# Expert blocks moved earlier, scatters regrouped, and sixteen padding copies merged into two

### What does this kernel compute?

```python
# attention: q, k, v = x @ qkv_w.T, rotated by position; 16 heads of 16
attn = einsum('bhqd,bhkd->bhqk', q, k) * SCALE + alibi
w = softmax(attn, axis=-1)
x = layernorm(x + (w @ v).reshape(B, N, C) @ proj_w.T + proj_b)
# experts: E = 8, K = 2, hidden width 128
shared = silu(X @ sW1 + sb1) @ sW2 + sb2
activation = sqrt(softplus(X @ routing_W.T + expert_bias))
top_vals, top_idx = top_k(activation, 2)
combine = sum(one_hot(top_idx, E) * top_vals[..., None], axis=-2)
routed = sum over e of combine[:, e] * (silu(X @ rW1[e] + rb1[e]) @ rW2[e] + rb2[e])
x = layernorm(X + shared + routed)
```

### What was edited?

Three things change. The sixth scatter of each batch moves from step 84 to 86 and the seventh from 89 to 87; the last stays at 89. The blocks of the first group start 90 instead of 96 steps into its last batch's schedule, those of the second 92 instead of 97 at a spacing of 2.0 instead of 1.8 steps. The padding of `d_x`, 8 copies of 256 KB for each of its two buffers, sent in pairs 8 steps apart, becomes one transfer of 2 MB for each buffer, both at step 43, in which each 1 KB row is written to all eight regions; the wait ahead of a group's first block asks for 32 instead of 256.

```diff
--- before.py
+++ after.py
@@ -53,7 +53,7 @@
 RANK = 77
 PLACE = 77
 TABLE = (77, 78, 79, 80, 81, 82)
-SCATTER = (78, 79, 81, 83, 84, 84, 89, 89)
+SCATTER = (78, 79, 81, 83, 84, 86, 87, 89)
 UP = (76, 77)
 GATE = 85
 DOWN = (99, 101)
@@ -71,7 +71,7 @@
 
 
 GROUPS = (6, 6, 2)
-BLOCKS_AT = ((96, 4.0, 25, 252, 4.0), (97, 1.8, 27, 148, 2.0), (104, 1.25, 15, 128, 3.0))
+BLOCKS_AT = ((90, 4.0, 25, 252, 4.0), (92, 2.0, 27, 148, 2.0), (104, 1.25, 15, 128, 3.0))
 FINALS_AT = ((278, 12.4, 6, 356, 13), (158, 7, 6, 214, 7), (138, 4, 2, 300, 6))
 
 
@@ -527,7 +527,7 @@
             if j == 0:
                 e.wait_ge(s_tab, g + 1)
                 e.wait_ge(rows_w, 16 * 8 * (LAST_OF[g] + 1))
-                e.wait_ge(pad_w, 32 * E)
+                e.wait_ge(pad_w, 32)
             row = e.value_load(tab[0:1, g, j:j + 1], min_val=0, max_val=E * REGION - ROWS)
             wrow = e.value_load(tab[0:1, g, JMAX + j:JMAX + j + 1], min_val=0, max_val=(E - 1) * 128)
             if q >= NX:
@@ -613,10 +613,11 @@
                     e.dma_start(d_rb.rearrange("(x r) c -> r x c", r=128)[k], bias2[1 + k]).then_inc(rb_w, 16)
                 e.wait_ge(rb_w, 32)
                 e.dma_start(sb2[0:2, :], d_rb[E * 128:E * 128 + 2, :]).then_inc(rb_in, 16)
-            if 0 <= s - PADS < 8 * E and (s - PADS) % 8 == 0:
-                r0 = (s - PADS) // 8 * REGION
+            if s == PADS:
                 for i in range(2):
-                    e.dma_start(d_x[i][r0:r0 + ROWS], A["x"][0, 0:ROWS]).then_inc(pad_w, 16)
+                    e.dma_start(d_x[i].rearrange("(x r) c -> r x c", x=E)[0:ROWS],
+                                A["x"][0, 0:ROWS].rearrange("r (x c) -> r x c", x=1).broadcast_to([ROWS, E, C])
+                                ).then_inc(pad_w, 16)
             for q in LOAD_BLOCKS.get(s, ()):
                 load_block(q)
             for i in range(4):
```

### What did one profiled run look like?

How to read it: one execution, slowest core, us unless ns; L and a number is a source line. 1 busy time by engine, 2 the same in 40 slices (tenths; PEclk the granted TensorE clock), 3 DMA queues, 4 the chain that set the end, 5 groups by cost and what they waited for, 6 DMA issues and landing times.

```text
span 1530.5 us, 34124 instructions
## 1 busy us (share of the span) xinstructions
PE 1395.3 (91%) x11166; PEld 754.7 (49%) x11166; DVE 1148.3 (75%) x2632; ACT 1018.6 (67%) x1742; POOL 719.5 (47%) x654
## 2 busy tenths in 40 slices
PE   7889999999999989999999999998899898887877
PEld 4434444444444434555555545454456464445555
DVE  7777778788888887777776778778876586644677
ACT  1467667677767767777777776776577587665434
POOL 2434373645555444644525453725566443545441
PEclk8899999999999999999999999999899899999899
DMA  7434453434443334555656453445468677468542
GB/s 208 142 95 128 138 159 108 138 115 134 121 124 125 108 122 137 174 182 160 191 161 190 128 153 106 153 149 168 154 220 261 192 223 243 128 186 296 186 138 83
DMA packets 172778, 242.07 MB, mean 158 GB/s; under 512 B 58248, under 2 KB 91103, under 8 KB 172351
## 3 DMA queue, kind: packets, MB, share of 16 engines
q1 hardware_dynamic: 142170, 181.18, 39.0%
q0 software_dynamic: 10752, 29.37, 5.9%
q10 hardware_dynamic: 19684, 29.33, 5.5%
HBM read 152.53 MB, written 91.44 MB: 159 GB/s over the span
## 4 chain that ended last, share of the span: by engine, by line
PE 59%; DVE 13%; SPq 9%; issue 6%; DMA 5%; POOL 4%; ACT 2%; another core or an unknown queue 0%; ACTq 0%; POOLq 0%; DVEq 0%
PE pS L674 13%; PE pV L729 12%; PE pG L753 5%; PE pS L682 5%; DVE negm L990 4%; PE pG L762 3%; PE pG L775 3%; PE pG L856 3%; PE pG L864 3%; PE pG L837 2%; DMA d_rec<-scr 2%; PE pG L848 2%; DMA rb<-d_rec 2%; PE pT L698 1%; PE pT L706 1%
## 5 line engine op out<-in xcount | busy, mean ns | idle before, releaser
L990 DVE TENSOR_REDUCE negm<-pS 128x1 f32<-128x512 f32 x1024 | 658.1, 682 | 221.1 <-PE pS L674 180.6
L1438 ACT ACTIVATE ee<-pT,slp 128x512 f32<-128x512 f32 x1024 | 649.7, 684 | 213.5 <-PE pT L698 167.3
L674 PE MATMUL pS<-ka,qa 62*128 62x512 f32 x1024 | 397.4, 455 | 2.5 <-ACT ee L1438 1.3
L698 PE MATMUL pT<-qa,ka 64*128 64x512 f32 x1024 | 395.3, 453 | 0.0
L682 PEld LDWEIGHTS pS<-mAB,tri 64*128 64x128 bf16 x2048 | 117.6, 96 | 428.8 <-issue 405.1
L682 PE MATMUL pS<-mAB,tri 64*128 64x64 bf16 x2048 | 237.6, 197 | 68.5 <-DVE negm L990 39.9
L729 PE MATMUL pV<-ee,vv 128*32 128x512 f32 (+1 forms) x2048 | 286.4, 632 | 0.0
L706 PE MATMUL pT<-mAB,tri 64*128 64x64 bf16 x2048 | 237.0, 196 | 4.8 <-ACT ee L1438 4.8
L1622 POOL TENSOR_TENSOR raw<-raw,rope 128x512 f32<-128x512 f32 x61 | 77.9, 1277 | 252.6 <-DVE sh L1027 252.5
L674 PEld LDWEIGHTS pS<-ka,qa 62*128 62x128 f32 x1024 | 173.3, 192 | 30.9 <-DVE negm L990 17.4
L698 PEld LDWEIGHTS pT<-qa,ka 64*128 64x128 f32 x1024 | 172.7, 191 | 0.0
(11 more groups left out here) (203 smaller groups left out, 2256.0 us busy)
## 6 DMA issues: line engine op xcount, KB each, us to landing
d_part<-parts SPq DMA_DIRECT2D x63, 512.0 KB, 2.8
qa<-d_part SPq DMA_DIRECT2D x378, 64.0 KB
wb<-in_wb SPq DMA_DIRECT2D x77, 256.5 KB
xg<-d_x SPq DMA_DIRECT2D x77, 256.0 KB
d_y<-yb ACTq DMA_DIRECT2D x77, 256.0 KB
ka<-d_part SPq DMA_DIRECT2D x128, 128.0 KB
xT<-in_xT SPq DMA_DIRECT2D x16, 512.0 KB
ka<-d_part SPq DMA_DIRECT2D x128, 64.0 KB
```

What stands on the lines that cost most here:

```text
L674: last = e.matmul(pS[:, k, :], qa[g % 4][r, i, t * 128:t * 128 + 128].bitcast(F32R), ka[g % 4][r, i, :].bitcast(F32R), start=(k == 1), sto ...
L698: last = e.matmul(pT[:, k, :], ka[g % 4][r, i, kt * 128:kt * 128 + 128].bitcast(F32R), qa[g % 4][r, i, :].bitcast(F32R), start=(k == 1), s ...
L990: e.tensor_reduce(negm[:, g % 2, j, t + k:t + k + 1], pS[:, k, :], AX, ALU.max, negate=True).then_inc(s_max, 1)
L1438: e.activation(ee[:, k, d % 7, :], pT[:, k, :], ACT.Exp, scale=slp[:, 6, h:h + 1]).then_inc(s_exp, 1)
```

### How long did it take before?

| what | value |
| --- | --- |
| time, median of 3 runs | 1526.31 us (1525.26 to 1532.3) |
| profiled execution | 1532.3 us, span 1530.5 us, granted clock 0.964 |
| PE busy | 1395.3 us (91%) |
| DVE busy | 1148.3 us (75%) |
| ACT busy | 1018.6 us (67%) |
| POOL busy | 719.5 us (47%) |
| moved by all queues | 242.07 MB, mean 158 GB/s |
| chain that ended last | PE 59%, DVE 13%, SPq 9%, issue 6%, DMA 5% |
| padding copies (L619) | 16 issues from 114.2 to 239.1 us, median 592 ns each |

### What did the forecast say?

The prediction took TensorE to set the pace in the attention phase, most of the span. Its terms, +5.5 - 1 + 1.5 - 2 = +4 us, gave 1530 us, range 1519 to 1543.

### What happened to the run time?

Change in run time: +1.1%.

| what | before | after |
| --- | --- | --- |
| time, median | 1526.45 us (1524.77 to 1532.3, 6 runs) | 1540.94 us (1537.17 to 1551.62, 6 runs) |
| ratio | | 1.0111, 95% interval 1.0084 to 1.014 |
| profiled execution | 1532.3 us, span 1530.5 us | 1537.53 us, span 1535.7 us |
| granted clock | 0.964 | 0.966 |
| PE, DVE, ACT, POOL busy, us | 1395.3, 1148.3, 1018.6, 719.5 | 1392.6, 1136.1, 1018.0, 720.3 |

The change costs 1.1%; the medians lie 14.5 us apart. The ratio on record is not the quotient of the two medians (1.0095), so where the two differ the text gives both: 1.0111 stands for about 17 us. The changed kernel's 25 executions on record have a median of 1543.11 us.

The account below looks back on a forecast made before the run.

Parts of the forecast that it names:

- the padding burst: Query and key loads for step 48 queue behind 4.2 MB sent at step 43; TensorE waits 4 to 7 us once.
- padding issues saved: Seven later pairs of padding copies vanish, 1.25 us of issue each, mostly hidden; 1 us credited.
- a stop of SyncE's at the borders between groups: At step 247 SyncE stops some 7 us for the last scatter; 0 to 2 us reach TensorE, at two borders.
- idle time filled: Earlier blocks, and the second group's wider spacing, fill a little idle time: 1 to 3 us back.
- TensorE sets the pace and only waits move: In the attention phase, most of the span, TensorE sets the pace; its work stays the same, only waits move.

### Why was the prediction right or wrong?

The prediction was 1530 us, a loss of about 4 us, as the sum of four terms: +5.5 for the padding burst, -1 for padding issues saved, +1.5 for a stop of SyncE's at the borders between groups, -2 for idle time filled. The kernel went to 1540.94 us against 1526.45, inside the range of 1519 to 1543 but 10.9 us above the forecast, a loss of 1.1% (0.8 to 1.4), over three times the one forecast.

**The main cause is the first group's start, 90 instead of 96 steps into its last batch.** With that one number changed alone the kernel took 1542.48 us against 1525.26. It costs twice: SyncE, which issues the transfers in program order, stops for a scatter that comes later in the schedule, and the loads of the group's first 25 blocks fall on bad places in SyncE's eight-step cycle.

1. *TensorE sets the pace and only waits move.* Right in the main: busy times hardly changed, while TensorE's waits for keys rose from 4.2 to 11.5 us, and it waited 6.7 us for rows of the first group's blocks where before it had no such wait. What it left out is the lower granted clock around the two large waits (0.50 and 0.66, under 2 and 3).

2. *The padding burst of about 14 us delays the query and key loads, TensorE waits 4 to 7 us once.* Right in mechanism and near in size. TensorE waited 5.6 us for keys, steps 47 to 55 took 7.8 us longer, and with the padding merged alone the kernel took 1532.27 us against 1525.26, a ratio of 1.0038. What was left out is the clock: TensorE, idle from 129.1 us, resumed at 134.6 at a granted clock of 0.50, 1.2 GHz, and kept it until about 139.7, where the kernel before had 1.00. The Trainium skill, page "TensorE: Matmul & The Clock Gate", section "What's actually happening", says that the default state is throttled and activity releases the throttle; the fall to 0.50 in the wait and the return to 1.00 by 140 us agree with it. The burst also held up SyncE itself: issuing two small loads behind it took 7.65 us instead of 1.23. The page "DMA: Bandwidth & Descriptors" of the Trainium skill, section "Queues, rings and completion order", says that a DMA engine takes the descriptors of a ring in their order; the trace agrees as far as it shows this: the key load that TensorE awaited was there at 134.6 us, after the burst, whose second half was issued at 115.9 and landed 16.6 us later.

3. *SyncE stops some 7 us for the last scatter, its loads slip, but 0 to 2 us reach TensorE.* The stop was sized well (SyncE waited 5.1 us in the changed kernel and 6.4 with the start at 90 alone). The step that failed is the next one. The prediction looked at the slack of the query and key loads and forgot the load that does the waiting: its own reader, the transposes of the first block, had moved to step 250 along with it, three steps behind. The slip of the queries and keys themselves cost nothing there: TensorE did not wait for them between 560 and 610 us. (Their slack was read from the first of these loads, 580.6 us for a use at 592.5; the last, in the trace of before, left only 6.7 us ahead of it.)

```profile
585.76 0.43 SPq L463 DMA_DIRECT2D ka<-d_part  x1
```

   In the changed kernel the last scatter left at 582.5, the block load at 586.5, and the transposes began at 589.4; TensorE waited 3.9 us there, and 7.0 us with the start at 90 alone. Steps 247 to 255 took 9.5 us longer. Of these, 3.1 us are block work done early, which came back by step 359, and 3.9 us the wait; for the rest there is a granted clock of 0.66 in two windows of 5 us, where the kernel before had 1.00.

4. *Left out altogether: where in the eight-step cycle the loads stand.* The start at 96 put the loads on residues 5 and 1 (the step modulo 8), where they filled SyncE's waits for the softmax sums and their reciprocals to make their way through DRAM. The start at 90 puts them on residues 7 and 3. A start at 94 has these residues without the stop for the scatter, and took 1533.84 us against 1525.26, about 9 us; while its blocks ran, TensorE waited 4.3 us for block rows and 3.6 us for keys. With TensorE's steps kept at 94 and only the loads moved two steps, back to residues 5 and 1, the kernel took 1524.68 us against 1523.9, no difference. So the place of the loads is what cost, and not the steps of TensorE's block work. This term is about half of the main cause: 8 us of the 15.7 that the start at 90 alone lost from step 247 to 359.

5. *Earlier blocks and the wider spacing give back 1 to 3 us.* Not seen. With the second group's blocks alone moved and spaced wider the kernel took 1526.29 us against 1525.26, a ratio of 0.9999. In the kernel before, TensorE was busy for 151.5 of 153 us in a stretch where the first group's blocks ran (702 to 855 us), so hardly any idle time was there to fill.

So the sum of +4 us was short by the two terms of the first group's start: 0 to 2 us for the border where 6 to 8 were lost (9.5 - 3.1 in the changed kernel, 15.7 - 8.0 with the start at 90 alone), and nothing for the place where 8 to 9 were lost.

Left open: the parts alone add up to 1.5% (0.38 + 1.17 - 0.01) and the whole costs 1.1%; the intervals allow a true difference of several us or none. The moved scatters were not run alone. They can explain a little of it: where both last scatters of a batch stand at step 89, the last one left 2.7 us after the start of GpSimd's operation ahead of them (576.4 to 579.1, with the start at 90 alone), and where only one stands there, 1.4 us (581.1 to 582.5, in the changed kernel). That is 1.3 us less for SyncE to wait at the border; whether it reaches the kernel's time is not shown. Nor is it shown why TensorE's waits for block rows after 1340 us, at the third group, grew from 1.7 to 10.3 us without a net loss there.

### What carries over to other kernels?

Where one engine issues nearly all transfers in program order, a load has a price that depends on its neighbours: put it where that engine must wait for a round trip anyway, and list what stands behind it and how soon that is wanted. When a schedule is shifted, check the load's own reader first, then the residue at which it falls in the repeating cycle. Small background copies spread over the cycle need not be overhead to be merged: here they fitted into its gaps, and the kernel with them merged took 1532.27 us against 1525.26.

### What did the runs show of the hardware?

A queue that is behind by 4.2 MB holds up its issuer as well as its data: two issues of 64 KB took 7.65 us directly behind the burst instead of 1.23, and four issues of 32 KB, normally 1.7 us together, took 9.13 us when the burst stood at step 45. While the burst ran, all queues together moved 308 and 319 GB/s in two windows of 5 us (115 to 125 us), with the DMA engines busy for 0.88 and all of the time, near the 303 GB/s estimated from the page of before. SyncE's two register loads and what goes with them took 1.6 us from the scatter's landing (584.9) to the block load's issue (586.5). In the kernel with the start at 94 the same 1.5 us stand between the fetch of the sums and the next block load (761.6 to 763.1), so a block load costs SyncE this time beyond its issues.
